# Spreading the attention of groups 2 to 5 on TensorE, storing nine rows apart, and idle products in the gate

### What is the reference?

```python
def gnn(x, adj, ...):
    mask = (adj > 0).astype(x.dtype)
    agg = mask @ x / jnp.maximum(jnp.sum(mask, axis=1, keepdims=True), 1.0)
    combined = jnp.concatenate([x @ W_self + b_self, agg @ W_nb + b_nb], axis=-1)
    return jax.nn.relu(combined @ W_comb + b_comb)

def ffn(x, positions, scales, value_weight, out_W, out_b):       # value_weight: 128 x 256 x 256
    distances = jnp.linalg.norm(x[:, :, None, :] - positions[None, None], axis=-1)
    attn = jax.nn.softmax(scales / (distances + 0.1), axis=-1)    # 128 weights for each row
    out = jnp.einsum('btn,btd,nde->bte', attn, x, value_weight)
    return out @ out_W.T + out_b

x = x + gnn(layernorm(x), adj, ...)
x = x + ffn(layernorm(x)[None], ...)[0]
```

### What does the change do?

`EARLY` goes from 8 to 6: TensorE spreads the weights of groups 2 to 5, no longer those of 6 and 7. The batches shift, so that the first holds group 6 alone and the following hold two groups each. Rows 13 to 21 of the weights, those of groups 6 to 8, are stored first, by a transfer of their own; rows 22 to 127 follow behind the second half of group 1's high part, and rows 0 to 12 are not stored any more. ScalarE waits for the nine rows behind the high part of group 2 and issues the loads of batches 0 and 1 there; it waits for the other rows behind that of group 5, and issues batches 2 and 3. Before, the four loads were issued behind groups 4, 5, 6 and 7. `SETTLED` goes from 7 to 5. In the gate TensorE does 5 more idle products (`over_d` with itself): 2 after each of the first transpose of z and the first distances, and 1 after the second transpose.

```diff
--- before.py
+++ after.py
@@ -38,18 +38,19 @@
 U_SLOTS = 3
 
 
-EARLY = 8
-STORED = 4
+EARLY = 6
+
+STORED_FIRST = 3
 SPAN = 2
 SPREAD_SLOTS = 4
 POOL_HIGH = 4
 HIGH_LEAD = 3
 
-SETTLED = 7
+SETTLED = 5
 X_CUTS = (0, 2, 5, 8, 11)
 ADJ_CUTS = (0, 5, 11)
 
-WARMING = {"start": 14, "mask": 4, "gate": 10, "turned": 2}
+WARMING = {"start": 14, "mask": 4, "z": 2, "zT": 1, "gate": 10, "turned": 2}
 
 
 def gnn_ffn(nc, x, adj_T, W_nb_parts, W_self_parts, b_comb, gate_parts, out_parts, V, attn_rows, out):
@@ -59,7 +60,8 @@
     N = attn_rows.shape[0]
 
     GROUPS = 3 + -(-(N - FIRST - SECOND) // GROUP)
-    BATCHES = -(-(GROUPS - EARLY) // SPAN)
+
+    BATCHES = -(-(GROUPS - EARLY + 1) // SPAN)
     ROWS = (P, R - P)
     assert D == 2 * P and N == P and P < R <= 2 * P and 2 * R <= 512 and GROUP * R <= 512
     assert TILES == X_CUTS[-1] == ADJ_CUTS[-1] and X_CUTS[1] == 2
@@ -85,9 +87,11 @@
     def slot_of(g):
         return (g - 1) % LOW_SLOTS
 
+    def batch_of(g):
+        return (g - EARLY + 1) // SPAN
+
     def batch(b):
-
-        return range(EARLY + b * SPAN, min(EARLY + (b + 1) * SPAN, GROUPS))
+        return range(max(EARLY, EARLY + b * SPAN - 1), min(EARLY + (b + 1) * SPAN - 1, GROUPS))
 
     ctx = ExitStack()
     with ctx:
@@ -264,6 +268,7 @@
         attnT_hi_made = sem("attnT_hi_made")
         attnT_lo_made = sem("attnT_lo_made")
         ident_r_made = sem("ident_r_made")
+        first_stored = sem("first_stored")
         attn_stored = sem("attn_stored")
         attn_in = [sem(f"attn_in{i}") for i in range(SPREAD_SLOTS)]
         v_hi_made = sem("v_hi_made")
@@ -505,18 +510,26 @@
             act.wait_ge(attn_turned, 1)
             nc.scalar.activation(attnT[:], attnT_bank[0:N, 0:R], ACT.Copy).then_inc(attnT_made, 1)
             nc.scalar.activation(attnT_parts[:, 0], attnT_bank[0:N, 0:R], ACT.Copy).then_inc(attnT_hi_made, 1)
+
+            n0, n1 = first(EARLY), first(EARLY + STORED_FIRST)
+            act.wait_ge(attnT_made, 1)
+            act.dma_start(attn_rows[n0:n1], attnT[n0:n1]).then_inc(first_stored, 16)
             split = 5
             for g in range(1, GROUPS):
                 if g == 1:
                     raise_first(1)
-                    act.wait_ge(attnT_made, 1)
-                    act.dma_start(attn_rows, attnT[:]).then_inc(attn_stored, 16)
+                    act.dma_start(attn_rows[n1:], attnT[n1:]).then_inc(attn_stored, 16)
                 else:
                     raise_u(g)
 
-                if STORED <= g < STORED + SPREAD_SLOTS:
+                if g == 2:
+                    act.wait_ge(first_stored, 16)
+                    load_attention(act, 0)
+                    load_attention(act, 1)
+                if g == 5:
                     act.wait_ge(attn_stored, 16)
-                    load_attention(act, g - STORED)
+                    load_attention(act, 2)
+                    load_attention(act, 3)
 
 
 
@@ -524,7 +537,7 @@
                     split += 1
                     split_high(split)
 
-                b = (g - EARLY) // SPAN
+                b = batch_of(g)
                 if g >= EARLY and g == batch(b)[-1] and b + SPREAD_SLOTS < BATCHES:
                     load_attention(act, b + SPREAD_SLOTS)
             assert split == GROUPS - 1
@@ -864,8 +877,11 @@
             position_squares(0)
             position_squares(1)
             turn_z(0)
+            warm("z", bank[4])
             square_distances(0)
+            warm("z", bank[4])
             turn_z(1)
+            warm("zT", bank[4])
             square_distances(1)
             pe.wait_ge(x_mid_kept, 2)
             for h in range(2):
```

### Where does the old version spend its time?

The page is one execution under the profiler, slowest core; times in us unless marked ns, Lnnn a source line. Parts: engine busy times, 40 slices in busy tenths (PEclk is TensorE's granted clock), DMA queues, the critical chain, the costliest instruction groups (busy, mean ns, idle before and its releaser), DMA issues.

```text
span 190.3 us, 3264 instructions; the slowest of 8 cores (184.4 to 190.3 us)
## 1 busy us (share of the span) xinstructions
PE 176.7 (93%) x1246; PEld 170.5 (90%) x1246; DVE 128.2 (67%) x252; ACT 118.2 (62%) x168; POOL 158.5 (83%) x67
## 2 busy tenths in 40 slices
PE   7778969999995899999999999999999999999990
PEld 7677836989995899999999999999999999999980
DVE  0565468589474999787777778787868686865111
ACT  3235545787676368686868686868787777752100
POOL 2336799769999729999999999999999999999500
PEclk9999995899999699999999999999999999999998
DMA  5999999999999989899999999999999970000001
GB/s 105 264 280 334 322 347 341 322 332 225 308 260 334 235 281 314 313 338 286 258 361 281 321 261 380 272 328 279 360 283 303 379 287 32 3 0 0 3 0 37
DMA packets 10945, 47.42 MB, mean 249 GB/s; under 512 B 1201, under 2 KB 1842, under 8 KB 10930
## 3 DMA queue, kind: packets, MB, share of 16 engines
q1 hardware_dynamic: 8050, 37.64, 63.0%
q10 hardware_dynamic: 2880, 9.58, 16.8%
HBM read 46.95 MB, written 0.26 MB: 248 GB/s over the span
## 4 chain that ended last, share of the span: by engine, by line
PE 69%; DMA 20%; SPq 4%; ACT 2%; DVE 2%; issue 1%; DVEq 0%
PE ps L858 45%; PE ps L860 19%; DMA v_raw<-V 9%; DMA attn_bc<-attn_rows 6%; DMA attn_rows<-attnT 5%; PE ps L743 2%; PE ps L835 1%; SPq L299 1%; ACT v_hi L413 1%; SPq L332 1%; DVE ps L699 1%; SPq L303 1%; PE ps L929 1%; PE ps L873 1%; PE ps L840 0%
## 5 line engine op out<-in xcount | busy, mean ns | idle before, releaser
L399 POOL TENSOR_TENSOR v_low<-v_raw,v_hi 128x1536 fp32r<-128x1536 f32 (+2 forms) x44 | 147.9, 3399 | 8.7 <-ACT v_hi L413 8.7
L858 PE MATMUL ps<-u_parts,v_hi 128*128 128x340 f32 x512 | 139.3, 354 | 3.0 <-DVE u_parts L708 3.0
L860 PE MATMUL ps<-u_parts,v_low 128*128 128x170 f32 x512 | 124.0, 242 | 0.0
L858 PEld LDWEIGHTS ps<-u_parts,v_hi 128*128 128x128 f32 x512 | 97.1, 190 | 3.4 <-POOL v_low L399 2.9
L860 PEld LDWEIGHTS ps<-u_parts,v_low 128*128 128x128 f32 x512 | 98.7, 193 | 0.0
L708 DVE TENSOR_TENSOR u_parts<-ps,u_parts 128x510 fp32r<-128x510 f32 (+2 forms) x86 | 54.1, 671 | 27.5 <-ACT u_parts L440 27.2
L440 ACT ACTIVATE u_parts<-ps 128x510 fp32r<-128x510 f32 (+2 forms) x86 | 46.2, 585 | 36.4 <-PE ps L860 31.8
L413 ACT ACTIVATE v_hi<-v_raw 128x1536 fp32r<-128x1536 f32 (+2 forms) x43 | 62.2, 1450 | 4.7 <-DMA attn_rows<-attnT 2.5
L699 DVE TENSOR_TENSOR ps<-attn_bc,ps 128x510 f32<-128x510 f32 (+1 forms) x74 | 46.7, 676 | 2.8 <-DMA attn_bc<-attn_rows 2.8
L743 PE MATMUL ps<-over_d 128*128 128x128 f32 x60 | 10.7, 352 | 1.0 <-POOL over_d L349 1.0
L743 PEld LDWEIGHTS ps<-over_d 128*128 128x128 f32 x60 | 10.1, 262 | 1.1 <-POOL over_d L349 1.0
(11 more groups left out here) (98 smaller groups left out, 73.5 us busy)
## 6 DMA issues: line engine op xcount, KB each, us to landing
v_raw<-V SPq DMA_DIRECT2D x41, 768.0 KB, 20.8
attn_bc<-attn_rows ACTq DMA_DIRECT2D x18, 510.0 KB, 10.5
v_raw<-x SPq DMA_DIRECT2D x3, 384.0 KB, 10.0
v_raw<-V SPq DMA_DIRECT2D x2, 512.0 KB, 13.2
v_raw<-W_nb_parts SPq DMA_DIRECT2D x1, 513.0 KB, 5.8
v_raw<-W_self_parts SPq DMA_DIRECT2D x1, 513.0 KB, 11.9
v_raw<-adj_T SPq DMA_DIRECT2D x1, 510.0 KB, 10.8
v_raw<-adj_T SPq DMA_DIRECT2D x1, 425.0 KB, 8.9
```

Of the source, the lines that this page charges most:

```text
L399: nc.gpsimd.tensor_tensor(v_lo[:, slot_of(g), 0:n].rearrange("p n k e -> p n (k e)"), v_raw[:, slot_of(g), 0:n], v_hi[:, g % HIGH_SLOTS, 0 ...
L858: nc.tensor.matmul(o_bank[e][:, 0:2 * R], v_hi[:, high, i, k, cols], parts.rearrange("p a r -> p (a r)"), start=begins, stop=False)
L860: return nc.tensor.matmul(o_bank[e][:, R:2 * R], v_lo[:, low, i, k, cols], parts[:, 0], start=False, stop=ends)
```

### What were the times without the change?

| what | before |
|---|---|
| time, median of 2 | 193.16 us (193.11 to 193.21) |
| the profiled execution's own time / span of its slowest core | 192.17 us / 190.3 us |
| spans of cores 0 to 7 | 189.7, 186.9, 188.2, 189.7, 190.3, 184.6, 189.9, 184.4 us |
| busy on the slowest core (4) | TensorE 93%, GpSimd 83%, VectorE 67%, ScalarE 62% |
| TensorE's waits for VectorE's low part of u, core 4 | 3.0 us in 2 waits, the longest 2.7 |
| spreading products (L849), core 4 | 34, 4.8 us busy in all |
| bytes moved, mean rate, core 4 | 47.42 MB, 249 GB/s |

### Did it help?

The kernel now needs 5.7% more time.

The changed kernel takes 201.32 us (median of 11 runs, 200.32 to 202.59) against 192.26 us of the kernel before in runs beside it: a ratio of 1.0566, 95% interval 1.0509 to 1.0622. It is 5.7% slower.

What follows compares the result with a forecast made beforehand. The prediction took TensorE as nearly full from 37 us, with GpSimd limiting the rest. From 193.16 us it took 2 for the front and 1.3 for the gate, giving 189.8 us, range 185.8 to 194.0.

Steps and rivals of the forecast that it cites:

- The step that failed: In the store queue: the other 106 rows, ahead of the loads, take to about 47.5 us, by the 9.61 us of 128 rows.
- the first loaded weights would come at 52 us and the next at 57 us: At VectorE, groups 6 and 7: loads in a row land about 5 us apart, making two waits of some 2 us each.
- leave 1.5 to 2 us of gain: At TensorE's front: of 5.8 us from wait, clock and fewer spreading products, 1.5 to 2 us stays after waits return.
- part of the low clock behind the wait: TensorE behind the wait for the first loaded weights: clock 0.52 for 3 us, costing 1.4 us, part of which stays.
- The gate: TensorE from 32 to 36 us at clock 0.61: full clock would end it 1.5 us sooner; 1.3 us counted.
- Twelve spreading products fewer: On TensorE: spreading weights for fewer groups saves 12 x 4.8/34 = 1.7 us.
- GpSimd would limit a larger gain: At the end: GpSimd finishes its last seven pieces at 178.9 us, close ahead of TensorE, so larger front gains are partly lost.
- The forecast's way to a slower kernel: Loads take 11.76 us each behind the store, group 7's weights land near 65: 195 us; slower by over 2%, chance 0.08.

### Why was the prediction wrong?

The forecast was 189.8 us, a little faster than before (its own terms, 193.16 - 2 - 1.3, give 189.9); it became 201.3 us, 5.7% slower than the kernel before beside it.

The main cause is the row count of the second store. Storing the attention weights in 9 and 106 rows, in the place of 128, made the 106 rows take 19.4 us where 128 had taken 9.6 us, and held up the load behind them: group 6's weights were used only at 61.0 us, and TensorE's longest wait grew from 2.7 to 7.5 us. Runs show it from both sides: the changed kernel with the same 106 rows stored as 10 and 96 (called the recut store below) falls from 1.0566 times the kernel before to 1.0156, and the kernel before with nothing changed but its store cut in 22 and 106 rows rises to 1.0513 times itself, while a cut in 32 and 96 rows stays at 1.0024. The packets show the way it works: never more than two rows of the store are in flight at once (up to six of the 128 before), and of the 128 packets of the load behind it the last 16, the share of two engines, wait until the store is through. The Trainium skill says in "DMA: Bandwidth & Descriptors", section "Why a DMA increments its semaphore by 16 and not by 1", that a transfer from such a queue is split over the largest number of engines, at most 16, that divides the slowest dimension of both its sides, here the row count: by that 128 and 96 rows run on 16, 10 on 10, 9 on 9 and 106 on 2. The traces agree, with 19.4 us for 106 rows in two kernels, and with 112 of 128 load packets started by 54 us and no other before 55.2 us. The Trainium skill says on the same page, in "Queues, rings and completion order", that each engine takes one queue's descriptors in their order; the 16 late packets agree.

Point by point:

- The step that failed: the 106 rows would be through by about 47.5 us, scaled from the 9.61 us of 128 rows. They were through at 56.06 us. The bytes fell by a sixth and the time doubled: by that rule of the Trainium skill 53 rows stand on each of two engines, in the place of 8 on each of sixteen.
- That the first loaded weights would come at 52 us and the next at 57 us: they were used at 61.0 and 63.7 us. With the recut store the first were used at 52.5 us, so this estimate was right for a store spread over all engines. The next were used at 54.9 us on the same core, without a wait, so the 5 us between two loads was too much.
- That moving two groups from spread to loaded weights would bring the wait back, but leave 1.5 to 2 us of gain: the wait came back, and larger. With the recut store the kernel was still 1.6% (0.8 to 2.3%) slower than before, where the forecast had counted on 1.7% faster, so it would have missed the direction without the row count too. While TensorE spread the weights itself, each of the groups 6 and 7 took 3.9 us (VectorE made their u at 52.81 and 56.69 us), an estimated 7.8 us for both. From store issue to first use the loaded weights took 17.6 us with the recut store (34.91 to 52.53) instead of 21.4 us (39.09 to 60.51), only 3.8 us less. That this makes up the 1.6% is argued from the traces; no run puts the two groups back on TensorE with the recut store.
- That ScalarE stands still until the nine rows have landed, before it issues the first loads, was not in the sum at all: 3.4 us, 1.1 us of them the issue of the two loads, in which the high part of group 3's u and the high part of V wait; TensorE stands 2.9 us for it. With the recut store and the stop taken away by waiting and loading one group later, the kernel took 1.0254 times the kernel before (1.0174 to 1.0335), no better than with the stop (1.0156, 1.0081 to 1.0232): VectorE then waited 5.66 us for group 6's weights.
- That part of the low clock behind the wait, 1.4 us, would go: it came out the other way. The granted clock from 60 to 70 us is 0.57 instead of 0.83, behind a wait of 7.5 us in the place of 2.7 us.
- The gate, where idle products were to win 1.3 us: they did hold the clock at 1.00, and the first product of the einsum started 2.4 us sooner. In time they are worth nothing that was measured: alone in the kernel before they gave 0.9993 times its time (0.9940 to 1.0045).
- Twelve spreading products fewer, 1.7 us: not measured by itself.
- That GpSimd would limit a larger gain was not put to the test, as there was no gain. Its idle time behind ScalarE doubled, from 8.7 to 17.4 us.
- The forecast's way to a slower kernel, loads that each wait their turn behind the store, had the right place and the wrong reason: it took each load as slow by itself, where the store ahead held it up on two of the sixteen engines.

### What carries over to other kernels?

Before a transfer is cut in parts, look at the row count of each part: here 106 rows took twice as long as 128, and cutting them once more, in 10 and 96, gave back four of the 5.7%. Here the transfer that ran on few engines also held the next one of its queue, for its share on those engines, so its cost landed at the next load's wait and not at its own line. And a load that is started sooner only helps by as much as it lands sooner; here that was 3.8 us, and the work that used to cover it was 7.8 us.

### What did the runs show of the hardware?

- The time of a store of small rows did not go by its bytes: 128 rows of 680 bytes took 9.6 us, 106 rows 19.4 us (19.4 us again in the kernel before with its store cut in 22 and 106 rows) and 9 rows 5.7 us, all beside the stream of V on the other queue. Even the nine rows, 6 KB, needed 5.7 us.
- A load can be seven eighths through and land 7 us later: 112 of 128 packets had started by 53.8 us, the last at 60.3 us, and the weights were used at 61.0 us.
- Five idle products kept TensorE's granted clock at 1.00 from 28 to 36 us on all eight cores of each of the four profiled kernels that have them. Without them four of the 16 cores of two profiles kept it (the kernel before, and the same with its store cut in 22 and 106 rows); the other twelve had 0.50 to 0.87 from 28 to 32 us.
